# A kernel of two transformer layers on one core: the carried row of the softmax denominators taken through memory and added by GpSimd, and the intra-tile products moved ahead of the gate and up products

## Chip, cores and metric

One core of a Trainium2 chip (trn2) runs the whole program. The metric is device microseconds (us) of one execution.

## What is computed

The input is 2 sequences of 1024 rows of 256 numbers. A first layer adds a gated linear recurrence and a sparse feed-forward net (the top 102 of 1024 hidden values of a row survive) to each row; a second layer adds a linear attention with slots and a feed-forward net whose weights come from a table of 16 numbers. The change touches the second layer's attention. For each of 16 heads, with M = 64 slots (cut from the reference):

```python
z = jax.lax.cumlogsumexp(s, axis=2)          # over time, for every slot
es = jnp.exp(s)
enz = jnp.exp(-z)                            # 1 / running sum of es
A = jnp.where(mask, jnp.einsum('bhtd,bhjd->bhtj', q, k) * scale, 0.0)
ok = enz * jnp.einsum('bhtj,bhjm->bhtm', A, es)
qv = jax.nn.softmax(ok, axis=-1)
W2 = jnp.where(mask, jnp.einsum('bhtm,bhjm->bhtj', qv * enz, es), 0.0)
o = jnp.einsum('bhtj,bhjd->bhtd', W2, v)
```

## The kernel before

The 2048 rows are cut into 16 tiles of 128 rows (time on the partitions). After a prologue that prepares weights, each tile i goes through 4 groups g of 4 heads; a step (i, g) is written once per engine (`step`), and a loop (`tiles`) runs over the tiles. Every engine executes its own list in the order in which it is written, and semaphores join the lists. `unit(eng, sem, i, g)` is a wait of an engine for the g-th event of tile i. The first layer runs two tiles ahead inside the same steps: on VectorE (DVE) a tile's search of the top 102 values is a string of 25 operations on 128 x 1024 numbers, MAX8 (L1030) and MATCH_REPLACE8 (L1027) by turns, which `TOP_OF` deals out to the steps and `some(n)` places within a step.

What the prediction follows in a step, by the lines of the kernel before:

- TensorE (PE): 8 transposes of q and k (L642); the running sum of `es` within the tile, a product with the triangle `tri`, to which a product of `last_row` (ones in its last row alone) with the same group's `csum` of the tile before adds the carried sums (L650 and L651 of `step`; the profile gives all products the line of the helper, L489); transposes of `pr` and `es` (L661, L666); in group 0 the down product (tile `w_lut,arena`); a wait for ScalarE's two copies of q and k (`c_qkT`); in group 0 the gate product and in group 3 the up product (tile `x_f,w_lut`, 36 matmuls); the intra-tile products A (`p_a`) and then the products for W2 (`p_w2`); `scores()`, which waits for DVE's masked A (`v_a`) and ends with `p_ok` and `p_su`; the q and k projection of the next group (tile `w_f,x_f`, `p_qk`), in groups 1 and 2 ahead of `scores()`, in groups 0 and 3 behind it, and in group 0 behind a wait for DVE's three products on the gate (`v_f`), as it writes over their banks; transposes of the gated output (L744), which wait for GpSimd (`g_og`); further products, with `p_s2`; in group 1 the first layer's transposes of the hidden values (L511), which wait for DVE (`z_hid`, L1038).
- ScalarE (ACT): two copies of q and k (L832, 512 columns each), copies of the transposes, then the copy of the sums from PSUM to `csum` (`c_cs`), then squares (L949).
- DVE: in group 0 first the normalisation of the row tile i+2 (L1006), which waits for its load (`l_x`); mask of A (L1347), mask of W2 (L1351), in group 0 three products on the gate (L1358), in group 3 three on up (L1343, ahead of L1347); reciprocal of `csum` (L1364); then the update of `s_qk`, `ox` and a minimum (L1378, L1381, L1383); the rotation of the next group's q and k (L1307, L1308).
- GpSimd (POOL): in group 1 the five operations of `l0_parts` (L1458, L1460); then the scaling of the output (L1538, L1540, L1544, the last with `g_og`); the rest of the rotation (L1550, L1551); L1560; `pr` (L1565, L1568).
- SyncE (SP): issues the DMAs. `load_x(i + 2)` (L418) fills `x_in`, which is also the buffer from which the finished tile is stored (L473, group 1).

```python
                if g == 0 and tile2:
                    reached(sp, st_out, i - 1, 16, 0)
                    apart(sp)
                    load_x(i + 2)
```

Of the kernel before, what the change touches and what calls it, by code (L numbers as in the profile page):

```python
# [16 lines left out]
F32 = mybir.dt.float32  # L17
# [31 lines left out]
ARENA = 12544  # L49
MISC = 11  # L50
Y_STEPS = 4
# [6 lines left out]

TOP_OF = {2: (0, 6), 3: (6, 14), 0: (14, 23), 1: (23, N_TOP - 1)}
TOP_FIRST = 8  # L60
# [33 lines left out]
def build(nc, a, out):  # L94
    with ExitStack() as ctx:
# [25 lines left out]
        tri = sb("tri", [P, P])  # L121
        last_row = sb("last_row", [P, P])
        ident = sb("ident", [P, P])
# [10 lines left out]
        s_v = sb("s_v", [P, HEADS // 2, DK])  # L134
        csum = sb("csum", [P, HEADS * M])


# [95 lines left out]
        b_top, h_top, h_pow, h_inv, z_scale, out_scale, h_up = (scales[:, 12 + n:13 + n] for n in range(7))  # L233

        xy_dram = nc.dram_tensor("xy_scratch", (TILES * P, D), F32, kind="Internal").ap()

# [92 lines left out]
        p_cs = sem("p_cs")  # L329
        c_cs = sem("c_cs")  # L330
        v_enz = sem("v_enz")
        p_esT = sem("p_esT")
# [62 lines left out]
        def _(sp):  # L395
# [29 lines left out]
            for dst, src in (  # L425
                (b_syn[:], a["b_syn"].to_broadcast([P, NSYN])),
                (rows[:, 0, :], a["b_out"].to_broadcast([P, D])), (rows[:, 1, :], a["gamma"].to_broadcast([P, D])),
                (rows[:, 2, :], a["beta"].to_broadcast([P, D])), (gnorm[:], a["gnorm"]),
                (tri[:], a["tri"]), (last_row[:], a["last_row"]),
                (rope_tab[:], a["rope"].rearrange("(t p) n -> p t n", p=P)),  # L430
                (ws1[:], a["ws1T"].rearrange("(k p) n -> p k n", p=P)),
                (ws2[0:16, :], a["ws2T"]), (ws2[16:17, :], a["bs2"]),
            ):
                sp.dma_start(dst, src).then_inc(ld_misc, 16)
# [30 lines left out]
            def step(i, g):  # L465
                now, nxt, prv, prv2, tile1, tile2 = parts(i, g)
                if g == 0 and tile2:
                    reached(sp, st_out, i - 1, 16, 0)
                    apart(sp)
                    load_x(i + 2)  # L470
                if g == 1 and has_before(i):
                    reached(sp, v_fin, i, 1, 0)
                    sp.dma_start(out[bass.ds((i - 1) * P, P), :], o_fin[:]).then_inc(st_out, 16)  # L473
                if g == 2 and tile2:
                    load_xy(i + 2)
# [6 lines left out]
            tiles(sp, step)  # L482
            sp.wait_ge(st_out, 16 * TILES)


        @block.tensor
        def _(pe):
# [147 lines left out]
            def step(i, g):  # L635
                now, nxt, prv, prv2, tile1, tile2 = parts(i, g)
                n1, p1, p2 = (g + 1) % GROUPS, (g - 1) % GROUPS, (g - 2) % GROUPS
                if now:

                    unit(pe, g_rope, i, g, 2, 2)  # L640
                    for h in range(2 * GH):
                        ins = pe.transpose(bank[:, h // GH, (h % GH) * P:(h % GH + 1) * P], qk[:, h * P:(h + 1) * P], ident[:])  # L642
                    ins.then_inc(p_qkT, 1)

                    unit(pe, c_es, i, g)
                    if g == 0:
                        reached(pe, reset_qk, i, 2, 2)
                    if g == 2 and tile1:
                        reached(pe, z_v, i + 1, VZ, 1)
                    mm(bank[:, 3, 0:256], tri[:], es[:, g % 2, :], True, False)  # L650
                    mm(bank[:, 3, 0:256], last_row[:], csum[:, g * 256:(g + 1) * 256], False, True).then_inc(p_cs, 1)  # L651
                if prv:
# [22 lines left out]
                if now:  # L675
                    unit(pe, c_qkT, i, g, 2, 2)
                if g == 0 and now:
                    ffn(w_gate, 0, p_gate)
                if g == 3 and now:
                    ffn(w_up, 0, p_up)  # L680
                if now:

                    unit(pe, c_v, i, g)
                    if g == 2 and tile2:
                        reached(pe, z_sb, i + 2, 2, 2)
                    for h in range(GH):
# [16 lines left out]
                def scores():  # L703

                    unit(pe, v_a, i, g)
                    unit(pe, v_su, i, g - GROUPS)
                    for h in range(GH):
# [122 lines left out]
        def _(act):  # L830
# [91 lines left out]
            def step(i, g):  # L922
# [76 lines left out]
        def _(dve):  # L999
# [316 lines left out]
            def step(i, g):  # L1316
# [18 lines left out]
                if g == 0 and tile2:  # L1335
                    l0_xn(i + 2)
                if g == 3 and now:

                    for n, (r, b, lo, w, k0) in enumerate(F_PARTS):
# [3 lines left out]
                        stt(f, f, h_scale[0:r, :], bank[0:r, b, lo:lo + w], ALU.mult, ALU.mult).then_inc(v_f, 1)  # L1343
                if now:
                    unit(dve, p_a, i, g)
                    unit(dve, p_ok, i, g - 1)
                    tt(heads(am, P), heads(bank[:, 4, :], P), tri[:, None, :].to_broadcast([P, GH, P]), ALU.mult).then_inc(v_a, 1)  # L1347
                if prv:
# [10 lines left out]
                if g == 3 and tile1:  # L1359
                    x_low(i + 1)  # L1360
                if now:
# [22 lines left out]
                if g == 3 and tile1:  # L1384
                    reached(dve, p_ok, i, GROUPS, GROUPS)
                    reached(dve, c_cs, i, GROUPS, GROUPS)
                    renew(i + 1, [s_qk[:], csum[:]], reset_qk)
                if nxt and g in (0, 3):
# [41 lines left out]
                if g == -1:  # L1430
                    dve.wait_ge(t_hot, 3 * LUT)
                    renew(0, [s_qk[:], csum[:]], reset_qk)
                some(len(top))
# [6 lines left out]
        def _(pool):  # L1440
# [85 lines left out]
            def step(i, g):  # L1526
                now, nxt, prv, prv2, tile1, tile2 = parts(i, g)
                if g == 3 and tile1:
                    unit(pool, v_rope, i, g, 2, 2)
# [106 lines left out]
```

## Time and profile before

| what | value |
|---|---|
| three runs | 1549.23, 1549.8, 1551.27 us (median 1549.8) |
| profiled execution | 1550.44 us, its span 1548.5 us |
| mean granted clock of TensorE | 0.98 |
| busy: PE, DVE, ACT, POOL | 93%, 82%, 38%, 41% of the span |
| chain that ended last | PE 65%, DVE 25%, issue 7%, ACT 1% of the span |
| DMA engines | 18 GB/s over the span |

The span is the time from the first to the last instruction of the profiled execution; the run's time holds 1.9 us more. A product of 32-bit numbers stands in the profile as two matmuls. Durations on PE overlap, so a product's cost is read from the start of one to the start of the next. Times of a row are us from the span's start.

### The profile page before, as it was taken

The numbers are of one execution on the slowest core, as the hardware profiler recorded it, in microseconds if no ns is written. First come the engines' busy times: TensorE is split into PE (matmuls) and PEld (weight loads), VectorE is DVE, ScalarE is ACT, GpSimd is POOL, SyncE is SP. The second block draws the span as 40 slices with busy tenths as digits, with TensorE's granted clock in tenths as the row PEclk, the third lists the DMA queues.
The fourth block names the chain that finished last, engine by engine and source line by source line (L and its number), as shares of the span: only waits on it lengthen the run. The fifth ranks groups of instructions, "written<-read, shape, count | busy, mean of one in ns | idle before, by whom it ended". The sixth has DMA issues, their size and how long they took to land.

```text
span 1548.5 us, 29284 instructions
## 1 busy us (share of the span) xinstructions
PE 1436.8 (93%) x9996; PEld 1028.2 (66%) x9996; DVE 1265.2 (82%) x1888; ACT 591.6 (38%) x1852; POOL 628.7 (41%) x749
## 2 busy tenths in 40 slices
PE   3777589999999999999999999999999999998997
PEld 2333257777776767676777767676777777776776
DVE  7999888878888888888887978888988888887442
ACT  2134523334433434343334434343433344433343
POOL 2102434344534344444444443444544444433343
PEclk9999789999999999999999999999999999999999
DMA  9050000000000000000000000000000000000000
GB/s 327 31 167 28 7 1 8 1 12 0 10 0 7 3 3 7 3 7 2 8 0 10 0 7 3 3 7 3 7 0 10 0 10 0 7 1 4 1 5 4
DMA packets 20303, 27.68 MB, mean 18 GB/s; under 512 B 2277, under 2 KB 18329, under 8 KB 19242
## 3 DMA queue, kind: packets, MB, share of 16 engines
q1 hardware_dynamic: 20266, 27.20, 5.2%
q8 instruction: 22, 0.36, 0.1%
q14 instruction: 15, 0.12, 0.0%
HBM read 23.00 MB, written 4.19 MB: 18 GB/s over the span
## 4 chain that ended last, share of the span: by engine, by line
PE 65%; DVE 25%; issue 7%; ACT 1%; DVEq 1%; DMA 0%; POOL 0%; POOLq 0%; SPq 0%; ACTq 0%
PE bank L489 58%; DVE zbuf L1027 7%; DVE top L1030 4%; PE bank L642 3%; DVE arena L1308 2%; DVE arena L1347 2%; DVE arena L1146 1%; PE bank L744 1%; DVE arena L1364 1%; PE bank L511 1%; ACT arena L973 1%; DVE w_f L1109 1%; DVE arena L1307 1%; PE bank L661 1%; PE bank L666 1%
## 5 line engine op out<-in xcount | busy, mean ns | idle before, releaser
L489 PE MATMUL bank<-arena 128*128 128x128 f32 (+3 forms) x3072 | 400.4, 286 | 19.6 <-DVE arena L1347 17.1
L489 PEld LDWEIGHTS bank<-arena 128*128 128x128 f32 (+2 forms) x3072 | 331.6, 184 | 72.9 <-issue 47.3
L832 ACT ACTIVATE arena<-bank 128x512 f32<-128x512 f32 (+2 forms) x400 | 203.1, 541 | 446.6 <-PE bank L744 337.6
L489 PE MATMUL bank<-w_f,x_f 128*128 128x512 f16 x1536 | 357.1, 381 | 8.3 <-ACT arena L832 7.1
L1030 DVE MAX8 top<-zbuf 128x8 f32<-128x1024 f32 x208 | 254.8, 1225 | 22.5 <-DVE zbuf L1027 6.0
L489 PEld LDWEIGHTS bank<-w_f,x_f 128*128 128x128 f16 x1536 | 141.6, 98 | 176.7 <-issue 14.1
L1550 POOL TENSOR_TENSOR arena<-arena 128x512 f32<-128x512 f32 x64 | 81.5, 1273 | 403.3 <-DVE arena L1308 365.9
L1027 DVE MATCH_REPLACE8 zbuf<-top,zbuf 128x1024 f32<-128x1024 f32 x192 | 232.2, 1209 | 0.0
L489 PE MATMUL bank<-wo,arena 128*128 128x256 f32 x512 | 129.6, 397 | 0.7 <-ACT arena L832 0.7
L1538 POOL TENSOR_SCALAR small<-small 128x4 f32<-128x4 f32 x64 | 12.3, 193 | 287.7 <-ACT arena L949 287.7
L973 ACT ACTIVATE arena<-arena,small 128x64 f32<-128x64 f32 x256 | 85.6, 337 | 70.4 <-DVE small L1383 70.4
L1347 DVE TENSOR_TENSOR arena<-bank,tri 128x512 f32<-128x512 f32 x64 | 43.7, 683 | 84.1 <-PE bank L489 84.1
L1364 DVE RECIPROCAL arena<-csum 128x256 f32<-128x256 f32 x64 | 111.4, 1741 | 0.0
L489 PEld LDWEIGHTS bank<-wo,arena 128*128 128x128 f32 x512 | 93.3, 192 | 18.9 <-ACT arena L832 0.9
L489 PE MATMUL bank<-s_qk,arena 128*128 128x64 f32 x512 | 99.8, 277 | 0.0
L1307 DVE TENSOR_TENSOR arena<-bank,rope_now 128x1024 f32<-128x1024 f32 x64 | 77.4, 1210 | 27.1 <-PE bank L489 27.1
L1560 POOL TENSOR_TENSOR arena<-arena 128x512 f32<-128x512 f32 x64 | 81.3, 1270 | 35.8 <-ACT arena L832 35.8
L982 ACT ACTIVATE arena<-arena 128x256 f32<-128x256 f32 x64 | 26.7, 417 | 147.9 <-DVE arena L1403 147.9
L1551 POOL TENSOR_TENSOR arena<-arena 128x512 f32<-128x512 f32 x64 | 81.2, 1269 | 0.0
L489 PEld LDWEIGHTS bank<-s_qk,arena 128*128 128x128 f32 x512 | 78.5, 194 | 0.0
L1308 DVE TENSOR_TENSOR arena<-bank,rope_now 128x1024 f32<-128x1024 f32 x64 | 77.7, 1214 | 0.0
L949 ACT ACTIVATE arena<-arena 128x128 f32<-128x128 f32 x256 | 76.0, 316 | 0.0
(198 smaller groups left out, 2364.6 us busy)
## 6 DMA issues: line engine op xcount, KB each, us to landing
wo<-in_u SPq DMA_DIRECT2D x4, 512.0 KB, 6.1
x_in<-in_u SPq DMA_DIRECT2D x16, 128.0 KB, 2.1
w_f<-in_wqT SPq DMA_DIRECT2D x2, 1024.0 KB, 6.4
w_f<-in_wvT SPq DMA_DIRECT2D x2, 1024.0 KB, 5.8
xy_scratch<-wo SPq DMA_DIRECT2D x4, 512.0 KB, 10.7
wo<-in_woT SPq DMA_DIRECT2D x1, 2048.0 KB, 8.2
xy_in<-xy_scratch SPq DMA_DIRECT2D x16, 128.0 KB, 2.1
result<-x_in SPq DMA_DIRECT2D x16, 128.0 KB, 1.7
```

Of the source, the lines that this page charges most:

```text
L489: return pe.matmul(o, lhsT, rhs, start=start, stop=stop)
L832: return act.activation(o, i_, ACT.Copy, scale=scale)
L949: act.activation(t1[:, w * P:(w + 1) * P], o_sb[:, w * P:(w + 1) * P], ACT.Square, accum_out=small[:, 4, w:w + 1]).then_inc(c_o, 1)
L973: act.activation(x, x, ACT.Exp, bias=small[:, 0, h:h + 1], scale=-1.0, accum_out=small[:, 1, h:h + 1]).then_inc(c_soft, 1)
L1027: dve.match_replace(out=zw, in_to_replace=top8[:, r % 2, :], in_values=src, imm_value=LOW).then_inc(z_top, 1)
L1030: dve.max(out=top8[:, r % 2, :], in_=src).then_inc(z_top, 1)
L1307: tt(t1.rearrange("p (h a m) -> p h a m", a=2, m=64), v, cos, ALU.mult).then_inc(v_rope, 1)
L1308: tt(t2.rearrange("p (h a m) -> p h a m", a=2, m=64), v[:, :, ::-1, :], sin, ALU.mult).then_inc(v_rope, 1)
L1364: dve.reciprocal(enz, csum[:, g * 256:(g + 1) * 256]).then_inc(v_enz, 1)
L1550: tt(half(qk, 0), half(t1, 0), half(t2, 0), ALU.subtract).then_inc(g_rope, 1)
L1551: tt(half(qk, 1), half(t1, 1), half(t2, 1), ALU.add).then_inc(g_rope, 1)
L1560: tt(to, o, sg[:, (g - 1) % 2, :].rearrange("p (q b n) -> p b q n", b=2, q=2), ALU.mult).then_inc(g_osg, 1)
```

## The change

The product with `last_row` goes, and with it the constant. The matmul with `tri` alone gives the sums within the tile, which ScalarE copies to `csum` as before. GpSimd, first thing in each step, adds `carry` to `csum` (`g_cs`); VectorE's reciprocal waits for that. SyncE, first thing in each step, waits for the addition, stores row 127 of the group's `csum` in memory, waits until that has landed, and loads it, spread over the 128 partitions, to `carry` for the next tile. On TensorE the products A now stand ahead of the gate product (group 0) and the up product (group 3). On VectorE the mask of A stands ahead of the three products of group 3, and in group 0 the reciprocal stands right behind the mask. `TOP_OF` moves one step of the search from group 0 to group 1, and one operation more of the search stands ahead of the rotation in group 0. The core of the diff:

```diff
-TOP_OF = {2: (0, 6), 3: (6, 14), 0: (14, 23), 1: (23, N_TOP - 1)}
+TOP_OF = {2: (0, 6), 3: (6, 14), 0: (14, 22), 1: (22, N_TOP - 1)}
...
@@ sync
             def step(i, g):
                 now, nxt, prv, prv2, tile1, tile2 = parts(i, g)
+                if now:
+                    unit(sp, g_cs, i, g)
+                    sp.dma_start(carry_dram[g:g + 1, :], csum[P - 1:P, g * 256:(g + 1) * 256]).then_inc(st_row, 16)
+                    unit(sp, st_row, i, g, 16, 16)
+                    sp.dma_start(carry[:, g * 256:(g + 1) * 256], carry_dram[g:g + 1, :].to_broadcast([P, 256])).then_inc(ld_carry[g], 16)
                 if g == 0 and tile2:
                     reached(sp, st_out, i - 1, 16, 0)
...
@@ tensor
-                    mm(bank[:, 3, 0:256], tri[:], es[:, g % 2, :], True, False)
-                    mm(bank[:, 3, 0:256], last_row[:], csum[:, g * 256:(g + 1) * 256], False, True).then_inc(p_cs, 1)
+                    mm(bank[:, 3, 0:256], tri[:], es[:, g % 2, :], True, True).then_inc(p_cs, 1)
...
                 if now:
                     unit(pe, c_qkT, i, g, 2, 2)
-                if g == 0 and now:
-                    ffn(w_gate, 0, p_gate)
-                if g == 3 and now:
-                    ffn(w_up, 0, p_up)
                 if now:
...
                     ins.then_inc(p_a, 1)
+                if g == 0 and now:
+                    ffn(w_gate, 0, p_gate)
+                if g == 3 and now:
+                    ffn(w_up, 0, p_up)
...
@@ scalar
                     unit(act, p_cs, i, g)
+                    reached(act, st_row, i, 16 * GROUPS, 0)
                     copy(csum[:, g * 256:(g + 1) * 256], bank[:, 3, 0:256]).then_inc(c_cs, 1)
...
@@ vector
+                def denominator():
+
+                    unit(dve, g_cs, i, g)
+                    unit(dve, g_pr, i, g - 1, 2, 2)
+                    dve.reciprocal(enz, csum[:, g * 256:(g + 1) * 256]).then_inc(v_enz, 1)
+
+                if now and g == 0:
+                    denominator()
...
-                if now:
-                    unit(dve, c_cs, i, g)
-                    unit(dve, g_pr, i, g - 1, 2, 2)
-                    dve.reciprocal(enz, csum[:, g * 256:(g + 1) * 256]).then_inc(v_enz, 1)
+                if now and g != 0:
+                    denominator()
...
+                if g == 0:
+                    some(1)
...
@@ gpsimd
             def step(i, g):
                 now, nxt, prv, prv2, tile1, tile2 = parts(i, g)
+                if now:
+                    unit(pool, c_cs, i, g)
+                    if g == 0:
+                        reached(pool, reset_qk, i, 2, 2)
+                    reached(pool, ld_carry[g], i, 16, 0)
+                    s = csum[:, g * 256:(g + 1) * 256]
+                    tt(s, s, carry[:, g * 256:(g + 1) * 256], ALU.add).then_inc(g_cs, 1)
```

The order of SyncE's DMAs in the loop over the tiles, groups 0 to 3 (its instructions without a tile's name are register and semaphore work), before:

```order
43 L418 DMA x_in<-in_u 128x256
44 L473 ISA
45 L473 DMA result<-x_in 128x256
46 L76 ISA
47 L422 DMA xy_in<-xy_scratch 128x256
```

and now:

```order
48 L473 DMA carry_scratch<-csum 1x256
49 L76 ISA
50 L475 DMA carry<-carry_scratch 128x256
51 L76 ISA
52 L76 REGISTER_ALU
53 L422 ISA
54 L422 DMA x_in<-in_u 128x256
55 L76 REGISTER_ALU
56 L473 DMA carry_scratch<-csum 1x256
```

The load of `x_in`, which was the first DMA of a tile, now stands behind the store and the load of group 0's carried row and the wait between them.

VectorE at the start of the loop over the tiles, group 0, now (before, the reciprocal stood behind the three products on the gate, and one MAX8 alone stood between the minimum and the rotation):

```order
291 L1017 TENSOR_SCALAR xn<-x_in,mean,rstd 128x256
292 L76 ISA
293 L1351 TENSOR_TENSOR arena<-bank,tri 128x512 [waits p_ok,p_a]
294 L76 REGISTER_ALU [waits g_cs]
295 L1356 RECIPROCAL arena<-csum 128x256 [waits g_pr]
296 L76 REGISTER_ALU [waits p_w2]
297 L1370 TENSOR_TENSOR arena<-bank,tri 128x512 [waits p_o]
298 L76 ISA
299 L1377 SCALAR_TENSOR_TENSOR arena<-arena,bank 128x384 [waits c_fth]
300 L1377 SCALAR_TENSOR_TENSOR arena<-arena,bank 128x256 [waits c_fth]
301 L1377 SCALAR_TENSOR_TENSOR arena<-arena,bank 48x128 [waits c_fth]
```

The normalisation of the row tile (now L1017) is still ahead of all this, so that what it waits for holds the mask, the reciprocal and the products back.

GpSimd in group 1, first layer's parts included, now (before, the group began with the first CAST):

```order
102 L1554 TENSOR_TENSOR csum<-csum,carry 128x256 [waits ld_carry1,c_cs]
103 L76 REGISTER_ALU
104 L76 ISA [waits z_c]
105 L1478 CAST x_part<-xnT 128x256 [waits z_mm]
106 L76 ISA
107 L1480 TENSOR_TENSOR xnT<-xnT,x_part 128x256 [waits z_part]
```

The addition waits for ScalarE's copy of the sums, and the parts and all that follows on GpSimd wait with it.

## Rows read from the trace of the kernel before

**Rows 1.** Timeline of SP: start us, us, engine line op out<-in.
```profile
650.27 0.36 SPq L473 DMA_DIRECT2D result<-x_in  x1
...
670.88 0.33 SPq L418 DMA_DIRECT2D x_in<-in_u  x1
734.40 0.35 SPq L473 DMA_DIRECT2D result<-x_in  x1
```
**Rows 2.** Timeline of PE in one tile; in brackets the idle time before, and its releaser.
```profile
693.57 0.59 PE L489 MATMUL bank<-csum,last_row 128*128 128x256 f32 x2
694.00 0.38 PE L661 MATMUL bank<-ident,arena 128*128 128x128 f32 x2
...
701.57 0.43 PE L489 MATMUL bank<-arena 128*128 128x64 f32 x2 [0.22 <-DVE arena L1347]
...
704.29 2.75 PE L489 MATMUL bank<-w_f,x_f 128*128 128x512 f16 x12
...
714.90 1.04 PE L642 MATMUL bank<-ident,arena 128*128 128x128 f32 x8
...
717.12 1.80 PE L489 MATMUL bank<-arena 128*128 128x128 f32 x16
...
722.28 0.43 PE L489 MATMUL bank<-arena 128*128 128x64 f32 x2 [0.66 <-DVE arena L1347]
...
725.00 0.61 PE L744 MATMUL bank<-ident,arena 128*128 128x128 f32 x4
...
733.52 1.04 PE L511 MATMUL bank<-ident,zbuf 128*128 128x128 f32 x8
```
**Rows 3.** Timeline of ACT in the same tile, groups 0 and 1.
```profile
694.70 0.66 ACT L832 ACTIVATE arena<-bank 128x256 f32<-128x256 f32 x2 [0.28 <-PE bank L666]
695.24 0.39 ACT L832 ACTIVATE csum<-bank 128x256 f32<-128x256 f32 x1
...
715.98 1.09 ACT L832 ACTIVATE arena<-bank 128x512 f32<-128x512 f32 x2 [0.19 <-PE bank L642]
...
717.91 0.39 ACT L832 ACTIVATE csum<-bank 128x256 f32<-128x256 f32 x1
```
**Rows 4.** Timeline of DVE in the same tile, groups 0 and 1.
```profile
697.68 0.40 DVE L1006 TENSOR_SCALAR xn<-x_in,mean,rstd 128x256 f32<-128x256 f32 x1
700.74 0.69 DVE L1347 TENSOR_TENSOR arena<-bank,tri 128x512 f32<-128x512 f32 x1 [2.66 <-PE bank L489]
...
702.09 1.06 DVE L1358 SCALAR_TENSOR_TENSOR arena<-arena,bank 128x384 f32<-128x384 f32 x3
...
721.48 0.67 DVE L1347 TENSOR_TENSOR arena<-bank,tri 128x512 f32<-128x512 f32 x1
...
730.33 0.42 DVE L1398 TENSOR_TENSOR s_v<-s_v,bank 128x256 f32<-128x256 f32 x1 [0.28 <-PE bank L489]
```
**Rows 5.** The chain that ended last, in order of time: two search operations and a reciprocal.
```profile
716.10 1.29 DVE zbuf L1027 x2
...
722.75 1.66 DVE arena L1364
```
**Rows 6.** Timeline of POOL in the same tile.
```profile
713.47 0.73 POOL L1565 TENSOR_TENSOR arena<-arena 128x256 f32<-128x256 f32 x1
...
714.84 0.40 POOL L1458 CAST x_part<-xnT 128x256 bf16<-128x256 f32 x1
...
719.64 0.19 POOL L1538 TENSOR_SCALAR small<-small 128x4 f32<-128x4 f32 x1 [1.57 <-ACT arena L949]
...
721.02 1.04 POOL L1544 TENSOR_TENSOR arena<-arena,small 128x512 f32<-128x512 f32 x1
```
**Rows 7.** The page: DMA issues, KB each, median us from issue to landing.
```profile
x_in<-in_u SPq DMA_DIRECT2D x16, 128.0 KB, 2.1
w_f<-in_wqT SPq DMA_DIRECT2D x2, 1024.0 KB, 6.4
...
result<-x_in SPq DMA_DIRECT2D x16, 128.0 KB, 1.7
```

More of the change, by code:

```diff
@@ L49 @@
 ARENA = 12544
-MISC = 11
+MISC = 10
 Y_STEPS = 4
@@ L121, in build @@
         tri = sb("tri", [P, P])
-        last_row = sb("last_row", [P, P])
         ident = sb("ident", [P, P])
@@ L135, in build @@
         csum = sb("csum", [P, HEADS * M])
+        carry = sb("carry", [P, HEADS * M])
         zbuf = sb("zbuf", [P, 2, NSYN])
@@ L233, in build @@
         b_top, h_top, h_pow, h_inv, z_scale, out_scale, h_up = (scales[:, 12 + n:13 + n] for n in range(7))
+        carry_dram = nc.dram_tensor("carry_scratch", (GROUPS, GH * M), F32, kind="Internal").ap()
         xy_dram = nc.dram_tensor("xy_scratch", (TILES * P, D), F32, kind="Internal").ap()
@@ L330, in build @@
         c_cs = sem("c_cs")
+        g_cs = sem("g_cs")
+        st_row = sem("st_row")
+        ld_carry = [sem(f"ld_carry{n}") for n in range(GROUPS)]
         v_enz = sem("v_enz")
@@ L428, in _ @@
                 (rows[:, 2, :], a["beta"].to_broadcast([P, D])), (gnorm[:], a["gnorm"]),
-                (tri[:], a["tri"]), (last_row[:], a["last_row"]),
+                (tri[:], a["tri"]),
                 (rope_tab[:], a["rope"].rearrange("(t p) n -> p t n", p=P)),
@@ L483, in _ @@
             sp.wait_ge(st_out, 16 * TILES)
+            for g in range(GROUPS):
+                sp.wait_ge(ld_carry[g], 16 * TILES)
         @block.tensor
@@ L645, in step @@
                     unit(pe, c_es, i, g)
-                    if g == 0:
-                        reached(pe, reset_qk, i, 2, 2)
                     if g == 2 and tile1:
                         reached(pe, z_v, i + 1, VZ, 1)
-                    mm(bank[:, 3, 0:256], tri[:], es[:, g % 2, :], True, False)
-                    mm(bank[:, 3, 0:256], last_row[:], csum[:, g * 256:(g + 1) * 256], False, True).then_inc(p_cs, 1)
+                    mm(bank[:, 3, 0:256], tri[:], es[:, g % 2, :], True, True).then_inc(p_cs, 1)
                 if prv:
@@ L706, in scores @@
                     unit(pe, v_su, i, g - GROUPS)
+                    if g == 0:
+                        reached(pe, reset_qk, i, 2, 2)
                     for h in range(GH):
@@ L1336, in step @@
                     l0_xn(i + 2)
+                if now:
+                    unit(dve, p_a, i, g)
+                    unit(dve, p_ok, i, g - 1)
+                    tt(heads(am, P), heads(bank[:, 4, :], P), tri[:, None, :].to_broadcast([P, GH, P]), ALU.mult).then_inc(v_a, 1)
+                def denominator():
[4 more added lines that the diff above has]
+                    denominator()
                 if g == 3 and now:
@@ L1343, in step @@
                         stt(f, f, h_scale[0:r, :], bank[0:r, b, lo:lo + w], ALU.mult, ALU.mult).then_inc(v_f, 1)
-                if now:
-                    unit(dve, p_a, i, g)
-                    unit(dve, p_ok, i, g - 1)
-                    tt(heads(am, P), heads(bank[:, 4, :], P), tri[:, None, :].to_broadcast([P, GH, P]), ALU.mult).then_inc(v_a, 1)
                 if prv:
@@ L1360, in step @@
                     x_low(i + 1)
-                if now:
-                    unit(dve, c_cs, i, g)
-                    unit(dve, g_pr, i, g - 1, 2, 2)
-                    dve.reciprocal(enz, csum[:, g * 256:(g + 1) * 256]).then_inc(v_enz, 1)
+                if now and g != 0:
+                    denominator()
                 def next_rope():
@@ L1385, in step @@
                     reached(dve, p_ok, i, GROUPS, GROUPS)
-                    reached(dve, c_cs, i, GROUPS, GROUPS)
-                    renew(i + 1, [s_qk[:], csum[:]], reset_qk)
+                    for n in range(GROUPS):
+                        reached(dve, ld_carry[n], i, 16, 16)
+                    renew(i + 1, [s_qk[:], carry[:]], reset_qk)
                 if nxt and g in (0, 3):
@@ L1431, in step @@
                     dve.wait_ge(t_hot, 3 * LUT)
-                    renew(0, [s_qk[:], csum[:]], reset_qk)
+                    renew(0, [s_qk[:], carry[:]], reset_qk)
                 some(len(top))
@@ L1527, in step @@
                 now, nxt, prv, prv2, tile1, tile2 = parts(i, g)
+                if now:
+                    unit(pool, c_cs, i, g)
+                    if g == 0:
+                        reached(pool, reset_qk, i, 2, 2)
+                    reached(pool, ld_carry[g], i, 16, 0)
+                    s = csum[:, g * 256:(g + 1) * 256]
+                    tt(s, s, carry[:, g * 256:(g + 1) * 256], ALU.add).then_inc(g_cs, 1)
                 if g == 3 and tile1:
@@ L1596 @@
     tri = _np.triu(_np.ones((P, P), _np.float32))
-    last = _np.zeros((P, P), _np.float32)
-    last[P - 1] = 1.0
     arrays = {
@@ L1602 @@
         "tri": tri,
-        "last_row": last,
         "rope": _np.concatenate([_np.cos(ang), _np.sin(ang)], axis=1).astype(_np.float32),
```

## The prediction

> **What bounds the kernel now.** I read first the chain of waits that ended last, to see which engine sets the end of each group; then the timelines of one tile on every engine. The table gives the chain to TensorE (PE) for 65% of the span and to VectorE (DVE) for 25%. The tiles repeat: two stores of a finished tile lie 84.13 us apart [rows 1], so a saving or a loss counts once per tile. In the tile that I follow, PE has two waits of size: 0.22 us ahead of the scores of group 0 and 0.66 us ahead of those of group 1, both for the mask of A [rows 2]. In between DVE works nearly without a gap (searches, rotation), and from the transposes of the hidden values at 733.52 to the next tile PE is the bound. All times below are those of this tile; a "shift" is the time of an event after the change less the time before, counted from the same start of the tile.
>
> **The product that goes.** It costs PE 0.43 us, from 693.57 to 694.00 [rows 2], 64 times: 27.5 us in all. Nearly none of it is worth anything. In group 1 the transposes start at 714.90 and A at 717.12 [rows 2], and A waits for the two copies of ScalarE (ACT), which start at 715.98 and take 1.09: until 717.07 [rows 3]. Without the product PE would stand at A 0.43 earlier and wait that long. Groups 2 and 3 have the same order, so I count zero there too (at most 0.05). Only in group 0, where the down product lies between, does PE arrive earlier by 0.43, and there something else decides, next.
>
> **The row tile's load.** Today SyncE issues it at 670.88 [rows 1], and DVE normalises the tile at 697.68 [rows 4]: 27 us of cover. Now the load is issued behind group 0's carried row, and the normalisation still stands ahead of the mask of A. The cover is gone, and the chain is:
> - The copy of the sums ends at 695.24 + 0.39 = 695.63 [rows 3]. The pair of copies ahead of it waited 0.28 for PE, which now comes earlier: 695.35.
> - A handover between engines costs 0.05 to 0.13 (717.07 to 717.12; the mask of group 1, 721.48 + 0.67, to the scores at 722.28) [rows 2 to 4]; I take 0.1. GpSimd's (POOL) addition of 128 x 256 is bounded by L1565, of the same shape, 0.73 [rows 6]: 696.18. Another 0.1 to the store: 696.28.
> - The store of 1 KB is in no row. The nearest is the store of 128 KB from the same memory, 1.7 from issue to landing [rows 7]. The ends are 0.36, the length of an issue itself [rows 1], and 2.1, a load. I take 1.7: 697.98, and 0.1 to SyncE's next issue.
> - That issue takes 0.33 and then come waits on registers: 0.45 to the row tile's issue at 698.53. The load takes 2.1 [rows 7]: 700.63. The load of the carried row, also 128 KB, lies in front of it; it costs between nothing and 0.6 (1024 KB take 6.4 against 2.1, so 4.3 for seven times 128 KB more [rows 7]). I take 0.1, as the DMA engines are otherwise idle, and 0.1 to DVE: 700.83.
> - The normalisation takes 0.40 [rows 4]. The mask starts at about 701.2, against 700.74 now, where it waited 2.66 for PE [rows 4]: shift +0.5. PE's earlier A buys nothing in these tiles.
>
> **DVE's new order in group 0.** From the mask to the end of the products on the gate it took 702.09 + 1.06 - 700.74 = 2.4 [rows 4]. The reciprocal, 1.66 [rows 5], now lies in between: the products end at 701.2 + 2.4 + 1.66 = 705.3, less 0.1 of a wait inside that goes. PE's scores start 0.83 after the mask and its next projection 2.7 later, at 704.29 [rows 2]; with the mask it would come at 704.8, but it writes over the banks of those products and waits until 705.3. PE's shift is +1.0 from there on: 0.5 for the load, 0.5 for the order. ACT and GpSimd hang on PE here, so I carry it through to group 1.
>
> **The search.** Two operations fewer lie between the rotation and the mask of group 1, 1.29 each [rows 5], 2.6 in all. The rotation itself starts about 1.2 late (0.5 and the second search operation ahead of it, less 0.35 of waits), so the mask of group 1 starts at 721.48 + 1.2 - 2.6 = 720.1. The wait of 0.66 on PE goes; the scores start at 722.28 - 0.66 + 1.0 = 722.6, shift +0.35. This is the one real gain. DVE has an operation more behind the minimum in group 1; it then had to wait for PE 0.28 at 730.33 [rows 4] and has come 1 us or more earlier, so that costs nothing.
>
> **GpSimd in group 1.** It now waits for the copy of the sums before the first layer's parts. The copy ends at 717.91 + 0.39 [rows 3], with the shift at 719.3; the addition is done at 720.1. The parts took from 714.84 to 719.64 - 1.57 = 718.07 [rows 6], 3.2: done at 723.4. The three operations that scale the output took from 719.64 to 722.06 [rows 6], 2.4: done at 725.8. PE wants the result for its transposes at 725.00 + 0.35 and gets it at 725.95. So the gain of group 1 is given back, and the shift is +0.95. Through the output's products and DVE's wait at 730.33 it reaches the transposes of the hidden values at 733.52 [rows 2, 4], and with them the rest of the tile, where PE is the bound and gains nothing (see above). In group 3 A moves ahead of up, but the sum of PE's work ahead of the scores is the same.
>
> **Sum.** Tiles 0 to 13 load a row tile: 14 x 0.95 = +13.3 us. Tiles 14 and 15 don't: there PE gains 0.43 and the wait for the mask in group 0, and in tile 14 also 0.66 in group 1: about 1.5 and 1.0, together -2.5. Net +10.8. The profiled execution took 1550.4, so it would be 1561.2; against the median of 1549.8 it is **1560.6 us**.
>
> Bounds of the unknown terms: with a store of 0.36 the mask starts at 699.9, PE's projection still waits for DVE's products and shifts by -0.3, and GpSimd holds the tile at -0.35: -4.9 - 2.5 = -7.4, 1542.4. With a store of 2.1 and 0.6 of queueing the shift is 0.95 + 0.9: +23.4, 1573.
>
> **Rivals.**
> 1. The load is in time (faster). For the mask not to wait, the chain from the copy to the mask must be shorter by over 2 us; from 1.0 shorter on, a tile no longer loses. Then PE gains 0.43 and its wait in group 0, 0.7 in all, and GpSimd passes on just that: 14 x -0.77 - 2.5 = -13.3, **1536.5**. Against it: two transfers of 1.7 and 2.1 in series with a wait between them stand in the diff. For it: only that 1 KB is little, and that the addition might be quick. Chance 0.08.
> 2. A small store lands sooner. Halfway between 0.36 and 1.7 it takes 1.0: the mask shifts by -0.2, a tile by +0.25, +3.5 - 2.5 = +1.0, **1550.8**. Chance 0.12. The Trainium skill (DMA: Bandwidth & Descriptors, Latency and other measured facts) puts a floor of about 0.8 us under the round trip of a tiny transfer to the chip's memory. If the store took that floor instead of the row's 1.7, the sum would come out at about 1548. No row here has a transfer of 1 KB by itself.
> 3. GpSimd's wait is not felt in group 1 (its parts run faster when nothing else does, or the transposes are not what PE waits for): the shift stays at +0.35, 14 x 0.35 - 2.5 = +2.4, **1552.2**. For it: the three operations had 2.9 us to spare. Chance 0.1.
> 4. More queueing: the carried row's load, which reads one row of memory 128 times, takes its 0.6 and more, and the store 2.1: up to **1573**. Chance 0.15.
> 5. The product removed counts in full, as the chain's share of PE would suggest: -27.5, **1522**. ACT's copies speak against it. Chance 0.05.
>
> **Chances.** The forecast has 0.5. A difference of 0.2%, some 3 us, is about what a measurement here can tell from none. Rivals 1 and 5 are faster, with a little of 2: 0.16. Same: most of 2 and 3: 0.17. Slower: the forecast and rival 4: 0.67. The range of 1545 to 1570 leaves out rivals 1 and 5 (0.13) and the top of rival 4 (0.06).
>
> **What would show it.** In the new profile: the row tile's load issued some 2.2 us after the carried row's store, in every tile to the 13th; DVE idle ahead of the normalisation (L1017) with a DMA as releaser, some 3 us, and no idle time ahead of the mask of group 0; PE idle ahead of group 1's projection, released by the products on the gate (L1377), 0.5; no wait at group 1's scores; PE idle ahead of the transposes of the output in group 1, released by GpSimd, 0.6; A right behind ACT's copies with 0.4 of idle PE in groups 1 to 3; a tile of 85.1 instead of 84.13. Idle PE of 0.4 missing there, or a tile under 84, would make me wrong about the product; a load that lands before 699 would make me wrong about the sign.

## The result and the profile after

The changed kernel takes 1553.24 us (median of 20 runs, 1551.0 to 1556.65) against 1549.8 for the kernel before (median of 20, 1546.27 to 1555.75). The ratio is 1.0019, with a 95% interval of 1.001 to 1.0028: slower, by some 3 us. The prediction was 1560.6, so the direction was right and the size was not: 3.4 us instead of 10.8. The two profiled executions differ more (1556.65 against 1550.44; the first was the slowest of its 20), so what follows compares tiles, and sums from the profile are somewhat larger than what a typical run holds.

The page of the change: shares of the chain that ended last, and the transfers with their median us from issue to landing.

```profile
PE 58%; issue 14%; DVE 12%; POOL 8%; DMA 4%; ACT 3%; POOLq 1%; SPq 0%; DVEq 0%; ACTq 0%
...
carry<-carry_scratch SPq DMA_DIRECT2D x64, 128.0 KB, 2.9
...
x_in<-in_u SPq DMA_DIRECT2D x16, 128.0 KB, 2.6
```

DVE's share fell from 25% to 12%, and two releasers appear that had 0% before, GpSimd and a DMA; ACT went from 1% to 3%.

The tiles of the change are not alike. Start to start of the transposes L535, one per tile, three of the 13 full tiles that load a row tile take 83.5 to 83.7 us and ten take 85.0 to 86.7; before, most took 84.13. The windows view of one tile of each kind, and of the stretch of 8 us at the start of the scores of group 0 in each: us, busy of PE, PEld, DVE, ACT, POOL, granted clock, DMA share, GB/s.

```profile
532.18:617.34 85.16, 82.56 (x594) 59.67 (x593) 71.23 (x107) 32.64 (x112) 40.05 (x51) 0.98 0.04 11
617.34:700.99 83.65, 81.00 (x594) 59.27 (x592) 71.03 (x107) 32.62 (x112) 40.06 (x51) 1.00 0.04 11
542.00:550.00 8.00, 7.84 (x44) 5.19 (x45) 6.82 (x12) 0.09 (x1) 0.00 (x0) 0.79 0.00 0
627.20:635.20 8.00, 7.85 (x57) 6.11 (x58) 7.96 (x13) 1.65 (x8) 0.00 (x0) 1.00 0.00 0
```

In the first tile the granted clock was 0.79 in that stretch (part of it at 1.2 instead of 2.4 GHz), in the second 1.00. The timeline of PE in the two: the scores behind the wait for the mask, and the projection behind them.

```profile
542.04 0.43 PE L500 MATMUL bank<-arena 128*128 128x64 f32 x2 [1.31 <-DVE arena L1351]
...
545.04 4.31 PE L500 MATMUL bank<-w_f,x_f 128*128 128x512 f16 x12
...
627.23 0.43 PE L500 MATMUL bank<-arena 128*128 128x64 f32 x2 [1.34 <-DVE arena L1351]
...
630.24 2.76 PE L500 MATMUL bank<-w_f,x_f 128*128 128x512 f16 x12
```

PE idles 1.3 us ahead of the scores in both; before it was 0.22 [rows 2]. Behind the pause the same 12 matmuls take 4.31 us in one tile and 2.76 in the other. In the profile ten of the 13 tiles have a projection of 3.9 to 5.1 us there, and they are the ten long ones. The length of the pause does not tell them apart: it is 1.22 to 1.76 us in the ten and 1.24 to 1.34 in the other three.

The undisturbed tile, from 617.34 (the kernel before's tile began at 692.26), on PE, ACT, DVE and POOL:

```profile
640.86 1.04 PE L653 MATMUL bank<-ident,arena 128*128 128x128 f32 x8
...
643.08 1.80 PE L500 MATMUL bank<-arena 128*128 128x128 f32 x16 [0.30 <-ACT arena L842]
...
647.41 0.33 PE L500 MATMUL bank<-arena 128*128 128x64 f32 x2
...
650.26 0.66 PE L754 MATMUL bank<-ident,arena 128*128 128x128 f32 x4
...
658.42 1.09 PE L522 MATMUL bank<-ident,zbuf 128*128 128x128 f32 x8
```
```profile
641.94 1.64 ACT L842 ACTIVATE arena<-bank 128x512 f32<-128x512 f32 x4 [0.18 <-PE bank L653]
643.43 0.42 ACT L842 ACTIVATE csum<-bank 128x256 f32<-128x256 f32 x1
```
```profile
625.99 0.41 DVE L1017 TENSOR_SCALAR xn<-x_in,mean,rstd 128x256 f32<-128x256 f32 x1 [3.16 <-DMA x_in<-in_u]
626.31 0.68 DVE L1351 TENSOR_TENSOR arena<-bank,tri 128x512 f32<-128x512 f32 x1
...
655.64 0.42 DVE L1418 TENSOR_TENSOR s_v<-s_v,bank 128x256 f32<-128x256 f32 x1 [0.70 <-PE bank L500]
```
```profile
643.93 0.73 POOL L1554 TENSOR_TENSOR csum<-csum,carry 128x256 f32<-128x256 f32 x1 [2.86 <-ACT csum L842]
...
647.79 0.19 POOL L1565 TENSOR_SCALAR small<-small 128x4 f32<-128x4 f32 x1
...
649.17 1.04 POOL L1571 TENSOR_TENSOR arena<-arena,small 128x512 f32<-128x512 f32 x1
```

DVE stands 3.16 us at the row tile's load. PE stands 0.30 at ACT's copies in group 1, where the product used to be. As shifts from the start of the tile, measured against predicted:

| event | before | after | shift | predicted |
|---|---|---|---|---|
| mask of A, group 0 | 8.48 | 8.97 | +0.49 | +0.5 |
| projection behind the scores | 12.03 | 12.90 | +0.87 | +1.0 |
| scores, group 1 | 30.02 | 30.07 | +0.05 | +0.35 |
| output transposes, group 1 | 32.74 | 32.92 | +0.18 | +0.95 |
| transposes of the hidden values | 41.26 | 41.08 | -0.18 | +0.95 |
| next tile | 84.13 | 83.65 | -0.48 | +0.95 |

So an undisturbed tile is shorter than before. By groups (start to start of the transposes of q and k) it took 22.64, 24.09, 17.06 and 20.34 us before, and 23.52, 22.86, 17.06 and 20.21 now: +0.88, -1.23, 0 and -0.13. Behind the -1.23 stands a wait of PE in group 1 that rows 2 leave out:

```profile
730.92 2.76 PE L489 MATMUL bank<-w_f,x_f 128*128 128x512 f16 x12 [0.64 <-ACT arena L832]
```

ACT is late there because it waits for DVE's minimum. The minimum now comes 1.63 us earlier in the tile (34.61 instead of 36.24), and both this wait and the 0.66 ahead of group 1's scores are gone.

The loss comes from the falls of the clock: the ten long tiles together exceed 83.6 by 18.8 us. The kernel before has such tiles too, three of the same 13 (85.14, 87.77 and 85.14 us), and together they exceed 84.13 by 5.7 us. They lose it in group 1, where its waits of 0.66 and 0.64 lie: that group's granted clock is 0.93, 0.88 and 0.93 there, and 1.00 in the group before and behind it. For the 13 tiles the balance is 13 x (83.6 - 84.13) = -6.9 for the undisturbed tile and 18.8 - 5.7 = +13.1 for the clock, together +6.2 as measured (1105.60 against 1099.36 us).

SyncE in the next tile (start, length, issue): the store of the row, the load of the row, the load of the row tile.

```profile
704.98 0.23 SPq L473 DMA_DIRECT2D carry_scratch<-csum  x1
706.10 0.32 SPq L475 DMA_DIRECT2D carry<-carry_scratch  x1
706.87 0.34 SPq L422 DMA_DIRECT2D x_in<-in_u  x1
```

### The profile page after: what moved, and what is told of

Its sections match the earlier page's. It is cut to its first block, busy times and chain, and to the rows that moved or that the text cites. A ratio compares the mean times of both kernels' runs of the same rounds, so it can differ in the third digit from the quotient of the medians.

```text
span 1554.9 us, 29558 instructions
## 1 busy us (share of the span) xinstructions
PE 1428.1 (92%) x9868; PEld 1006.3 (65%) x9868; DVE 1259.1 (81%) x1888; ACT 584.6 (38%) x1852; POOL 673.4 (43%) x813
## 4 chain that ended last, share of the span: by engine, by line
PE 58%; issue 14%; DVE 12%; POOL 8%; DMA 4%; ACT 3%; POOLq 1%; SPq 0%; DVEq 0%; ACTq 0%
PE bank L500 51%; PE bank L653 3%; ACT arena L842 3%; DMA x_in<-in_u 2%; DVE zbuf L1049 2%; PE bank L754 2%; DVE top L1041 2%; DVE zbuf L1038 1%; DVE arena L1157 1%; POOL xnT L1480 1%; POOL arena L1578 1%; PE bank L522 1%; DMA carry_scratch<-csum 1%; POOL small L1567 1%; POOL arena L1571 1%
## 5 line engine op out<-in xcount | busy, mean ns | idle before, releaser
L500 PE MATMUL bank<-w_f,x_f 128*128 128x512 f16 x1536 | 378.1, 397 | 4.8 <-ACT arena L842 3.0
L842 ACT ACTIVATE arena<-bank 128x512 f32<-128x512 f32 (+2 forms) x400 | 196.5, 547 | 444.0 <-PE bank L754 356.6
L500 PEld LDWEIGHTS bank<-w_f,x_f 128*128 128x128 f16 x1536 | 146.1, 102 | 188.7 <-issue 42.3
L1554 POOL TENSOR_TENSOR csum<-csum,carry 128x256 f32<-128x256 f32 x64 | 46.5, 727 | 245.5 <-ACT csum L842 241.2
```

Of the source, the lines that this page charges most:

```text
L500: return pe.matmul(o, lhsT, rhs, start=start, stop=stop)
L842: return act.activation(o, i_, ACT.Copy, scale=scale)
```

## Experiments

The theory after the result: (A) the late load holds the mask of A back, PE pauses 1.3 us, and behind such a pause the clock falls in most tiles. Its rivals: the idle time itself costs, or GpSimd's new place does, or the moves are harmful; and, in favour of the change, that the removed product is what it gains by. All times are medians; the kernel before was run beside each of three sets of them and took 1550.02 (e1 to e4), 1551.85 (e5, e6, e7, e10) and 1549.43 (e8, e12, e13, e14), so a difference between runs of two sets is uncertain by some 2 us. The ratios are to the kernel before of the same set. "Tile" is the most frequent time from one L535 (L524 before) to the next.

| kernel | us | ratio, 95% | tile |
|---|---|---|---|
| e1 load first | 1511.57 | 0.9758 (0.9739 to 0.9777) | 81.95 |
| e2 three filling products | 1537.88 | 0.9926 (0.9908 to 0.9945) | 83.6 |
| e3 before, no product | 1541.13 | 0.9947 (0.993 to 0.9965) | 83.70 |
| e4 before, A first | 1540.21 | 0.9936 (0.9918 to 0.9953) | 83.62 |
| e5 e1, addition behind parts | 1507.79 | 0.9719 (0.9703 to 0.9734) | 81.67 |
| e6 e1, reciprocal put back | 1518.0 | 0.9786 (0.9771 to 0.9802) | 82.39 |
| e7 e1, search dealt as before | 1534.16 | 0.9884 (0.9866 to 0.9901) | 83.18 |
| e8 e2, reciprocal put back | 1537.47 | 0.9924 (0.991 to 0.9939) | 83.3 |
| e10 all moves, product kept | 1512.81 | 0.9754 (0.9736 to 0.9771) | 82.10 |
| e12 all moves, no product | 1503.72 | 0.9715 (0.97 to 0.973) | 81.67 |
| e13 e10, load late | 1527.74 | 0.9874 (0.9855 to 0.9894) | 82.7 to 83.2 |
| e14 one filling product | 1542.15 | 0.9959 (0.9943 to 0.9975) | 83.6 |

**The load first.**

```diff
             def step(i, g):
                 now, nxt, prv, prv2, tile1, tile2 = parts(i, g)
+                if g == 0 and tile2:
+                    reached(sp, st_out, i - 1, 16, 0)
+                    apart(sp)
+                    load_x(i + 2)
                 if now:
                     unit(sp, g_cs, i, g)
...
-                if g == 0 and tile2:
-                    reached(sp, st_out, i - 1, 16, 0)
-                    apart(sp)
-                    load_x(i + 2)
```

> The change, but SyncE issues the row tile's load first in group 0, ahead of the carried row's store and load. Theory A (the late load holds the mask of A of group 0, PE idles 1.3 us there, and after such a pause the granted clock of TensorE falls for a few us in most tiles): DVE no longer waits 3.2 us for the load, PE's idle time ahead of group 0's scores is under 0.2 us, the projection behind them takes 2.8 us instead of 4.2 to 5.1 in nearly all tiles, a tile takes 82 to 83 us instead of 85.0, in all 1510 to 1525 us. Theory B (the load matters only by its own half us, the clock falls for another reason): the projection still takes over 4 us in most tiles, the time falls by 14 x 1.3 us at most, to 1535 or more. Theory C (what costs is GpSimd's new place in group 1): no gain over 3 us, 1550 to 1556.

Four lines moved in SyncE's list take 41.7 us off (1553.24 to 1511.57). The timelines of DVE and PE in group 0 of a tile that starts at 680.63:

```profile
686.04 0.41 DVE L1017 TENSOR_SCALAR xn<-x_in,mean,rstd 128x256 f32<-128x256 f32 x1
686.45 0.69 DVE L1351 TENSOR_TENSOR arena<-bank,tri 128x512 f32<-128x512 f32 x1
```
```profile
688.46 1.08 PE L500 MATMUL bank<-arena 64*128 64x128 f32 x10
...
691.84 2.75 PE L500 MATMUL bank<-w_f,x_f 128*128 128x512 f16 x12
```

The mask starts 5.82 us into the tile instead of 8.97, the scores follow the products for W2 without a pause (the profile puts both in one row), and the projection takes 2.75. No tile is disturbed any more. Of the 41.7 us, 14 x (83.65 - 81.95) = 23.8 are the lateness itself; the clock accounts for the rest, some 18 (18.8 in the profiled execution).

**The pause filled.** The load stays late; only PE gets work for the gap.

```diff
                 def scores():
 
+                    if g == 0:
+                        unit(pe, c_cs, i, g)
+                        for _ in range(3):
+                            mm(bank[:, 3, 0:256], tri[:], es[:, g % 2, :], True, True)
                     unit(pe, v_a, i, g)
```

> The change, and in group 0, ahead of the wait for the masked A, PE computes the product with tri three times more into a bank that nobody reads (1.3 us of matmuls into the gap); the load stays late. Theory A (the pause makes the clock fall, and the fall is what costs): the projection behind the scores takes 2.8 us in nearly all tiles, a tile takes 83.7 us as the undisturbed ones of the change do, in all 1535 to 1540 us although there is more work. Theory B (the idle time itself is the cost, the clock has another cause): no gain, 1553 to 1556 us, with the projection over 4 us in most tiles as before.

```profile
702.70 1.56 PE L500 MATMUL bank<-arena,tri 128*128 128x256 f32 x6
704.10 0.38 PE L500 MATMUL bank<-arena 128*128 128x64 f32 x2
...
707.06 2.76 PE L500 MATMUL bank<-w_f,x_f 128*128 128x512 f16 x12
```

More work, 15.4 us less time, all tiles between 83.5 and 83.9, the projection at 2.76. This separates the fall of the clock from the idle time: the scores start 9.88 us into this tile, no earlier than without the filling (9.89). The Trainium skill (TensorE: Matmul & The Clock Gate, What's actually happening) says that the engine's clock gate opens or closes by how busy the engine has lately been. By that rule, useless products can pay; the 15.4 us here agree.

With one product instead of three (the same lines with `range(1)`):

> The change with one filling product (0.43 us) instead of three, so that a pause of 0.9 us is left of 1.3. Theory A (the clock falls after a long pause, more seldom after a shorter one): between the 1537.9 us of three products and the 1553 us of none, fewer tiles with a slow projection than 10 of 14. Theory B (any added work on PE heals it, the pause does not matter): 1537 to 1539 us. Theory C (the pause's length does not matter as long as there is one): 1553 us.

1542.15 us, over 12 runs from 1536.63 to 1547.47, against 1536.36 to 1542.17 with three. In its profile three of the 13 tiles have a slow projection and take 85.1 to 85.3, the others 83.5 to 83.9; the pauses left are 0.6 to 1.0 us. So the shorter pause makes the fall more seldom, not impossible: theory A of the three. The ranges of the two times overlap; what tells them apart is three slow projections against none.

**A late load without the pause.** All moves, the product kept, and in group 0 alone the store and load of a row that nobody uses; SyncE waits for ACT's copy, not for an addition.

```diff
+                if g == 0 and now:
+                    unit(sp, c_cs, i, g)
+                    sp.dma_start(carry_dram[g:g + 1, :], csum[P - 1:P, g * 256:(g + 1) * 256]).then_inc(st_row, 16)
+                    reached(sp, st_row, i, 16, 16)
+                    sp.dma_start(carry[:], carry_dram[g:g + 1, :].to_broadcast([P, 256])).then_inc(ld_carry, 16)
                 if g == 0 and tile2:
                     reached(sp, st_out, i - 1, 16, 0)
                     apart(sp)
                     load_x(i + 2)
```

> All moves of the change with the product kept, and only the row of group 0 stored and loaded (unused) ahead of the row tile's load, without GpSimd's addition in the chain, so that the load comes 0.8 us earlier than in the change but still late. Theory A (the load's lateness costs most where it opens a pause on PE; here the mask of group 0 comes 8.4 us into the tile, when PE gets there): no fall of the clock in most tiles, 0.4 to 0.9 us for a tile more than with the load early, 1518 to 1526 us. Theory B (a late load costs the same, pause or not): 1545 us or more.

```profile
697.68 0.43 PE L499 MATMUL bank<-arena 128*128 128x64 f32 x2 [0.33 <-DVE arena L1353]
...
700.79 2.76 PE L499 MATMUL bank<-w_f,x_f 128*128 128x512 f16 x12 [0.22 <-DVE arena L1379]
```

A pause of 0.33, no fall, and the second bracket is the wait of the projection for the products on the gate that the prediction had foreseen. It costs 14.9 us more than e10. Both the 0.6 to 1.1 us for a tile and the 1527.74 us lie a little above what was expected (0.4 to 0.9, and up to 1526).

**The product.** Left out of the kernel before (e3), and of the kernel with all moves (e12); the sums carried from tile to tile are then missing from the result, and the two serve only to price the product:

```diff
-                    mm(bank[:, 3, 0:256], tri[:], es[:, g % 2, :], True, False)
-                    mm(bank[:, 3, 0:256], last_row[:], csum[:, g * 256:(g + 1) * 256], False, True).then_inc(p_cs, 1)
+                    mm(bank[:, 3, 0:256], tri[:], es[:, g % 2, :], True, True).then_inc(p_cs, 1)
```

> The kernel before without the product of last_row and csum; the sums carried from tile to tile are left out, nothing takes their place. Theory A (in groups 1 to 3 PE waits for ScalarE's copies of q and k instead; only group 0 gains): 0 to 0.45 us for a tile, 1543 to 1550 us; in groups 1 to 3 A starts 2.2 to 2.3 us after the first transpose, as before. Theory B (the product counts in full, as PE is the bound): 64 x 0.43 = 27.5 us less, 1522 us.

> All moves of the change, without the product of last_row and csum and with nothing in its place (the sums carried from tile to tile are left out). Theory A (the product is worth 0.43 us in group 0 alone, and GpSimd's addition and the transfers cost what that gives): 81.6 to 81.8 us for a tile, 1505 to 1508 us, as fast as the version with the load first and the addition behind the parts. Theory B (it counts in full once the order is right): under 1490 us.

It is worth 0.43 us for a tile in both (84.13 to 83.70, 82.10 to 81.67), one product of four: in e3 group 0 takes 22.21 instead of 22.64, and the other groups what they took before, with PE idle 0.30 to 0.38 ahead of A in each. For 16 tiles that is 6.9 of the 9 us by which both times fell; the rest lies in the ends and in disturbed tiles (85.1 to 87.8 in the kernel before), which vary. So e3, at 1541.13, came out below the 1543 expected, and e12, at 1503.72, below the 1505.

**The moves.** A first alone, in the kernel before; then all of them with the product kept:

```diff
-                if g == 0 and now:
-                    ffn(w_gate, 0, p_gate)
-                if g == 3 and now:
-                    ffn(w_up, 0, p_up)
...
                     ins.then_inc(p_a, 1)
+                if g == 0 and now:
+                    ffn(w_gate, 0, p_gate)
+                if g == 3 and now:
+                    ffn(w_up, 0, p_up)
```

> The kernel before, with the products A moved ahead of the gate and the up products on PE, and the mask of A ahead of the three products of group 3 on DVE; the last_row product, the load and the rest stay. Theory A: the wait of 0.2 to 0.4 us for the mask in group 0 goes, group 3 gains nothing: 0.2 to 0.4 us for a tile, 1543 to 1547 us. Theory B (the reorder is the useful half of the change, as DVE is released 2 us earlier in group 0): over 1 us for a tile, under 1535 us.

> The kernel before with every move of the change (A first, mask and reciprocal placed as in the change, the search dealt out as in the change), but with the product of last_row and csum kept and nothing sent through memory. Theory A (the product removed is worth 0.43 us in group 0 alone): 0.1 to 0.45 us for a tile more than the change with the load first, 1513 to 1519 us. Theory B (the product counts in full): 1511.6 + 27.5 = 1539 us.

A first gives 0.51 us for a tile (0.39 in group 0, 0.13 in group 3, where nothing was expected), and 1540.21 us instead of the 1543 to 1547 expected. All moves together give 2.03 for a tile and 39 us in all. e10 and e1 are 1.2 us apart, so the whole carried row by memory and GpSimd, four more DMA pairs for each tile included, brings next to nothing against the product that it replaces: of the 0.43 that the product gives back, 0.28 are spent in group 1 waiting for GpSimd (see e5), and 0.15 are left for a tile (82.10 against 81.95).

**One move undone, the load first.** The search dealt out as before, and the reciprocal put back:

```diff
-TOP_OF = {2: (0, 6), 3: (6, 14), 0: (14, 22), 1: (22, N_TOP - 1)}
+TOP_OF = {2: (0, 6), 3: (6, 14), 0: (14, 23), 1: (23, N_TOP - 1)}
...
-                if g == 0:
-                    some(1)
```

> The load first, and the search operations dealt out as before the change (nine in group 0, one of them ahead of the rotation). DVE then has two operations more between the rotation and the mask of group 1. Theory A (the deal of the search gives a good part of the gain): the mask of group 1 comes after PE needs it, 0.5 to 1 us for a tile, 1519 to 1528 us. Theory B (it is worth nothing once the load is early): 1511 to 1513 us.

```diff
-                if now and g == 0:
-                    denominator()
...
-                if now and g != 0:
+                if now:
                     denominator()
```

> The load first, and the reciprocal of group 0 back behind the three products on the gate. With the load first the reciprocal lies where DVE would idle. Theory A: the rotation of group 1 starts 1.3 us later, but the mask of group 1 had 2.1 us of slack: 0 to 0.5 us for a tile, 1511 to 1519 us. Theory B (the early reciprocal is harmful, as the prediction had it with the late load): faster than 1511 us.

The deal of the search is worth 22.6 us, more than either theory said. In a tile it is 1.23, all of it in group 1 (22.86 against 24.09), where PE's waits of 0.66 for the mask and 0.64 for ACT are back. And four of the 13 tiles are disturbed again (three of 84.18 and one of 86.8), in group 1, as in the kernel before. The early reciprocal is worth 6.4 us (0.44 for a tile). With the load late:

> The change with the three filling products in group 0 (the load late, the clock undisturbed, 1537.9 us) and the reciprocal of group 0 back behind the products on the gate. Theory A (with the late load the early reciprocal makes PE's next projection wait 0.3 us for those products, and the wait reaches the tile's end): 83.3 us for a tile instead of 83.6, 1533 to 1536 us. Theory B (the wait is absorbed before the tile ends): 1537 to 1539 us. The prediction's own size for it, 0.5 us for a tile, would give 1531 us.

Here its return takes a tile from 83.6 to 83.3, but the medians differ by 0.4 us only, within both ranges, and the time is that of theory B. The sign for a tile is as predicted, the size 0.3 instead of 0.5; in time it can't be told from nothing.

**GpSimd's addition.** Behind the five parts in group 1, the load first:

```diff
-                if now:
-                    unit(pool, c_cs, i, g)
...
                 if g == 1 and tile2:
                     l0_parts(i + 2)
+                if now:
+                    unit(pool, c_cs, i, g)
```

> The change with the row tile's load first, and in group 1 GpSimd's addition moved behind the first layer's five parts. With the load first alone the time was 1511.6 us and PE still waited 0.2 us for GpSimd ahead of group 1's output transposes, and then DVE's hidden values came 0.6 us late. Theory A (the addition's wait for ScalarE's copy is on the path there): that wait goes, 0.2 to 0.5 us for a tile, 1504 to 1509 us. Theory B (the wait is covered, another releaser comes at the same time): 1511 to 1513 us.

1507.79 us, 3.8 less than e1, 0.28 for a tile: the wait was on the path, at about half of the 0.6 that the prediction had charged. This version computes what the reference asks and beats both kernels: 0.9719 of the kernel before.

## Why the prediction was wrong

The range held the measured time and the direction was as forecast, but both are luck: an undisturbed tile became 0.48 us shorter where the prediction had it 0.95 longer, and the clock, of which the prediction says nothing, turned that gain into a loss. Step by step, in its own order.

- **The waits of PE in the tile**: misread. The prediction found two of size, 0.22 and 0.66. The same timeline has a third, the 0.64 at 730.92 shown above, behind DVE's minimum. The gain that the prediction missed hangs on it.
- **The product removed is worth nothing in groups 1 to 3**: right. PE waits 0.30 to 0.38 us for ACT's copies there, and e3 and e12 give 0.43 for a tile, all of group 0.
- **The row tile's load**: right in mechanism; that the sum came out (the mask at 8.97 us into the tile, 8.94 predicted) was luck, as errors cancelled. The store of 1 KB was done and the next issue out after 1.12 us instead of 1.8; the next issue took 0.77 instead of 0.45, and the load behind the carried row's 2.6 instead of 2.2.
- **DVE's new order in group 0**: nearly right, +0.87 instead of +1.0 at the projection: 0.58 came with the scores and 0.29 behind them, where 0.5 and 0.5 were predicted. e8 gives 0.3 for the second.
- **The search and GpSimd in group 1**: this is the step that failed, by its size. The prediction let the search's new deal gain 0.65 at the scores ("the one real gain"), let GpSimd give 0.6 of it back, and so had the group at -0.05. It was -1.23, and e7 returns just that. The scores gained 0.82 against the shift of PE before them. GpSimd took 0.13 back in this tile, and 0.28 where e5 prices it. And by the transposes of the hidden values another 0.36 had been gained. GpSimd was charged too much mainly because ACT's copy of the sums was taken to come 1.0 late, with PE. It came 0.47 late (643.85 less 617.34, against 26.04 before), because the pair of copies ahead of it no longer waits for PE: the saving of 0.28 that the prediction had credited in group 0 and forgotten here (0.30 in group 1). The rest is 0.13 of PE's own shift and smaller allowances for handovers.
- **The rest of the tile at the shift of the transposes**: wrong. PE's wait of 0.64 went, so the projection ahead of the transposes of the hidden values started earlier, and these came at -0.18; DVE's search, whose last operation took 1.81 instead of 2.05, then held them about 0.3. The rest of group 1 gained 0.17 more, which no run explains, and group 3 another 0.13, where the prediction had nothing; e4 shows the same 0.13 with A first alone.
- **The clock**: no step of the prediction spoke of it. It had a pause on PE of about 1 us and priced it at its length. In the change the clock fell in ten of 13 tiles, 18.8 us together, against 5.7 in three tiles before. e2 shows the price: 15.4 us for filling the pause. Without the fall the change would have been faster, as e2 is, though it does more work.
- **Tiles 14 and 15**: from the start of tile 14 to the end the change takes 4.6 us less (172.96 against 177.54), where 2.5 were predicted. The stretch ahead of tile 1 went the other way, 4.7 us longer (276.34 against 271.6) where 0.95 was predicted; no run takes it apart.
- **Rival 1, the load in time**, was priced at 1536.5 (with 0.77 for a tile in the sum and 0.7 in the text); e1 is that case and took 1511.6. The sign was right, but the gain of group 1 was again missing.
- **The signs.** The late load, DVE's wait for it, the vanished wait at group 1's scores and the idle PE ahead of A came as listed. The two waits of PE that the list gives 0.5 and 0.6 did not: between the scores' last products and the projection of group 0 there are about 0.3 us more than before, and ahead of the output transposes of group 1 about 0.2. "A tile under 84" was to mean an error about the product; the undisturbed tile took 83.65, and the error was about group 1.

## What to carry to other kernels

A DMA put at the head of a queue that waits is put there together with all that stands behind it: look for the transfer that has slack only because it was first. Price a new pause on TensorE by its length and by the clock behind it; where a pause can't be closed, filling it with products into a free bank can be cheaper than leaving it. Before taking a product off the busiest engine, see what the next instruction waits for: three of four here were hidden behind ScalarE. And before pricing a change in order, list every wait of that engine through the whole tile: the one left out here was as large as the one that was counted.

## What the runs showed of the hardware

- The store of 1 KB from one partition let the next issue go 1.1 us after its own (704.98 to 706.10), against 1.7 to landing for 128 KB. The spread of one row over 128 partitions took 2.9, against 2.1 for a load of as many bytes before.
- A pause of 1.2 to 1.8 us on PE in a stream that was otherwise dense brought the clock to its lower level in ten of 13 tiles and left it alone in three, with the same instructions. With a pause of 0.6 to 1.0 (e14) it fell in three of 13; with waits of 0.66 and 0.64 in group 1 in three (the kernel before) and four (e7); with none over 0.4 (e1) in none.
- The search's last operation, with two inputs from the on-chip memory, took 1.28 us at 141.78, where no GpSimd operation ran when it began. Beside GpSimd it took 2.05 before and 1.81 after; GpSimd's L1565 beside it took 1.71 before, against 0.73 elsewhere [rows 6]:

```profile
731.25 2.05 DVE L1038 SCALAR_TENSOR_TENSOR zbuf<-zbuf,thr 128x1024 f32<-128x1024 f32 x1
```
```profile
732.17 1.71 POOL L1565 TENSOR_TENSOR arena<-arena 128x256 f32<-128x256 f32 x1
```

The Trainium skill (SBUF — State Buffer, Who interferes with whom) says that a VectorE instruction with two inputs in that memory contends with a GpSimd instruction that reads it, and that the ports they share are an exclusive lock. The rows agree on both sides (1.71 against 0.73, and 2.05 against 1.28); no run here was made to test it.
